# Graph attention kernel on eight cores: TensorE turns the normalised rows behind the second half of the weighting

**Profile.** One profiled execution on the slowest core, in us unless ns is written; L12 is line 12 of the kernel. 1 busy time (PEld: TensorE's weight loads), 2 busy tenths in 40 slices (PEclk: granted clock), 3 DMA queues, 4 the chain that ended last, 5 costly groups with the idle time before them and its releaser, 6 DMA issues.

```text
span 317.1 us, 6483 instructions; the slowest of 8 cores (312.9 to 317.1 us)
## 1 busy us (share of the span) xinstructions
PE 284.0 (90%) x2472; PEld 245.2 (77%) x2472; DVE 257.2 (81%) x561; ACT 200.2 (63%) x322; POOL 80.3 (25%) x90
## 2 busy tenths in 40 slices
PE   0599857978999999999999999988999999999696
PEld 0479747977999999999999999755566666677496
DVE  1886799999999999999999767696888888943661
ACT  1145667867777877678767784105669878696150
POOL 5224999700000000000000000050079900000400
PEclk9999987999999999999999999989999999999989
DMA  6977233777233431344000000000800000000000
GB/s 150 250 213 228 31 127 134 234 231 250 92 143 149 151 133 47 121 152 151 1 17 19 2 0 3 0 0 0 264 5 3 2 1 2 3 2 2 0 2 33
DMA packets 14162, 26.52 MB, mean 84 GB/s; under 512 B 3762, under 2 KB 11826, under 8 KB 12082
## 3 DMA queue, kind: packets, MB, share of 16 engines
q1 hardware_dynamic: 14132, 26.11, 26.3%
HBM read 25.85 MB, written 0.26 MB: 82 GB/s over the span
## 4 chain that ended last, share of the span: by engine, by line
PE 59%; DVE 22%; issue 11%; ACT 4%; DMA 2%; POOL 1%; DVEq 0%; ACTq 0%; POOLq 0%
PE pa L528 17%; PE pt L444 11%; PE pq L616 6%; PE pq L464 5%; PE pa L631 5%; PE pq L444 5%; DVE edge_mask L923 3%; PE pt L728 2%; PE pt L563 2%; DMA x_in_rows<-in_x 2%; PE pa L737 2%; DVE edge L937 2%; PE pa L597 1%; DVE bstats L963 1%; DVE ring L1031 1%
## 5 line engine op out<-in xcount | busy, mean ns | idle before, releaser
L528 PE MATMUL pa<-proj_a,weight_a 128*128 128x256 f32 x256 | 75.5, 295 | 2.6 <-issue 2.6
L528 PE MATMUL pa<-proj_a,weight_b 128*128 128x256 f32 x256 | 73.1, 285 | 0.0
L528 PE MATMUL pa<-proj_b,weight_a 128*128 128x256 f32 x256 | 73.0, 285 | 0.0
L528 PEld LDWEIGHTS pa<-proj_a,weight_a 128*128 128x128 f32 x256 | 49.6, 194 | 4.0 <-issue 4.0
L528 PEld LDWEIGHTS pa<-proj_b,weight_a 128*128 128x128 f32 x256 | 49.6, 194 | 0.0
L528 PEld LDWEIGHTS pa<-proj_a,weight_b 128*128 128x128 f32 x256 | 49.6, 194 | 0.0
L791 ACT CAST weight_a<-pq 128x1024 fp32r<-128x1024 f32 x32 | 32.5, 1017 | 22.2 <-PE pq L444 21.9
L402 POOL TENSOR_TENSOR brstd<-own_var,minus_half 128x1 f32<-128x1 f32 x16 | 8.9, 553 | 133.2 <-DVE own_var L974 133.2
L852 ACT ACTIVATE ring<-ring,least 128x1024 f32<-128x1024 f32 x32 | 37.1, 1158 | 7.3 <-DVE least L1031 7.3
L946 DVE TENSOR_TENSOR weight_b<-pq,weight_a 128x1024 fp32r<-128x1024 f32 x32 | 39.0, 1220 | 3.0 <-ACT weight_a L791 3.0
L937 DVE CUSTOM_DVE_ANT_0 edge<-s_row,edge_mask 128x2048 f32<-128x2048 f32 x16 | 38.6, 2415 | 1.1 <-ACT s_row L751 1.0
(11 more groups left out here) (164 smaller groups left out, 519.3 us busy)
## 6 DMA issues: line engine op xcount, KB each, us to landing
adj_in<-in_adj SPq DMA_DIRECT2D x16, 1024.0 KB, 6.4
x_in_rows<-in_x SPq DMA_DIRECT2D x4, 512.0 KB, 8.3
x_tile<-in_x SPq DMA_DIRECT2D x16, 128.0 KB, 3.1
w<-in_L_gnn_W SPq DMA_DIRECT2D x2, 1024.0 KB, 9.3
w<-in_L_gnn_W SPq DMA_DIRECT2D x1, 256.0 KB, 5.4
att<-in_L_gnn_attn SPq DMA_DIRECT2D x2, 128.0 KB, 6.1
target_rows<-in_L_gnn_h_target SPq DMA_DIRECT2D x1, 256.0 KB, 8.3
wk<-in_L_gnn_Wk SPq DMA_DIRECT2D x1, 256.0 KB, 2.9
```

What stands on the lines that cost most here:

```text
L528: last = pe.matmul(pa[:, t % 2, 0:D], weights[:, h, k * P:(k + 1) * P], rows[:, j, :], start=(j == 0 and i == 0), stop=(j == NT - 1 and i ...
```

**Timings so far.**

- time, median: 320.08 us
- the profiled execution: 318.92 us, its slowest core's span 317.1 us
- PE (TensorE) busy: 284.0 us, 90% of the span
- DVE (VectorE) busy: 257.2 us, 81%
- ACT (ScalarE) busy: 200.2 us, 63%

**Task.**

```python
h = maximum(layernorm(x), 0)
x = x + elu(softmax(where(adj > 0, leaky_relu(s1[:, None] + s2[None, :]), -9e15)) @ (h @ W))   # graph layer
h = maximum(layernorm(x), 0)                # "rows": normalised, then keys and values
k, v = layernorm(h) @ Wk + bk, layernorm(h) @ Wv + bv
# 8 heads: softmax(where(adj != 0, q k^T, -1e30)) @ v, then @ Wo, residual, layernorm
x = x + (ht + gelu(ht @ W1) @ W2)
```

**Change tried.** In each step TensorE issues `weigh(s-1, 1)` before `turn_rows(s-2)` and not behind it. No instruction is added or taken away, and the waits of both stay as they are; the loops of the other engines are unchanged.

```diff
             for s in B_STEPS:
                 turn_weights(s, 0)
+                weigh(s - 1, 1)
                 turn_rows(s - 2)
-                weigh(s - 1, 1)
                 turn_weights(s, 1)
                 weigh(s, 0)
```

**Effect.** The kernel now needs 1.2% less time.

The kernel with the change takes 315.53 us (median of 4 runs) against 320.02 us; the ratio is 0.988 with a 95% interval of 0.984 to 0.992. That is 2.5 to 5.3 us less. The ratio leaves out one execution of the kernel before, 343.46 us, in which cores ran at a lower granted clock.

A forecast was written before the change was run, and what follows sets the result against it. TensorE and VectorE were taken as nearly full, so only TensorE's idle time could be won: of 4.8 us of waits about 1 us stays, 2.2 us of the other 3.8 us goes; 320.1 - 2.2 = 317.9 us, range 316.2 to 320.0 us.

The forecast's parts named there:

- TensorE stops waiting for the normalised rows: Graph layer: the weighting's 24 matmuls run during TensorE's wait for normalised rows, 4.8 us in 7 waits; 2.2 us won.
- of the other 3.8 us I take a good half, 2.2 us: TensorE's 4.8 us of waits: about 1 us in the last turn stays; of the other 3.8 us, 2.2 us is won.
- 0.3 to 0.4 us: Even step: ScalarE's exponential starts earlier by the wait alone, 0.3 to 0.4 us, since it still waits for the 0.44 us turn.
- the halving: Graph layer: only 2.2 us of 3.8 us of waits is won, since VectorE becomes the limit next.
- VectorE has under 1 us of slack in a pair and becomes the limit next: Pair of steps in the graph layer: VectorE is busy 18.59 of 19.5 us, so it limits the gain to 2.2 us.
- The fear: Odd steps: ScalarE's copy waits for the whole weighting, delaying exponential and join 0.44 us in 8 steps; 323.6 us.

**Why the forecast had the right mechanism and too small a gain.**

**What was right.** The forecast was that TensorE stops waiting for the normalised rows in front of the weighting (the 24 matmuls that multiply half a tile's attention weights with the projected rows), and that this is a gain of 2.2 us. The mechanism is the one measured, but for one of its steps, below. TensorE's queue is worked off in order, so the wait of the turn for VectorE's normalising held back 24 matmuls that did not need it. The Trainium skill, "PSUM — Partial Sum Buffer", section "Engine vs sequencer instructions", says that matmuls start and complete in program order; by that, all 24 stand behind the wait, and the trace agrees: before, the turn started when the rows were there, and the first of the 24 matmuls 0.19 us behind it (123.74 and 123.93). Behind them hung ScalarE's exponential and VectorE's join, the first step on the way to the next normalising: a loop through three engines.

**The main cause, with its number.** In each even step VectorE stood idle for 0.57 us ahead of the join, since the exponential came late. With the weighting ahead of the turn this idle time is zero. A steady pair of steps takes 18.86 us and not 19.45 us, the gain is as large in each of six pairs, and the stretch from the first join to the last normalising takes 144.0 us and not 147.8 us, on every core. With the order of before and the normalising put 1.13 us earlier in VectorE's queue, the stretch is 145.0 us: the wait costs the time, not the order as such. With the new order in even steps alone it is 144.2 to 144.6 us, in odd steps alone 147.8 us as before: the even steps carry it.

**The step that missed: "of the other 3.8 us I take a good half, 2.2 us".** The graph layer became 3.8 us shorter, inside the 2.5 to 5.3 us by which the kernel did (4.5 us by the medians, 4.0 us when both kernels were run again). The sum took TensorE's waits for the rows in front of a weighting, 3.8 us (1.73 us in the first even step, 0.96 us in the first odd one, 0.28 us in each of four later even ones), and halved them. That the whole sum would have hit the 3.8 us is luck: the 0.96 us are worth nothing (with the new order in odd steps alone this wait is gone and the layer takes as long as before), and each of six even steps is worth about 0.6 us whatever its wait, 1.73 us in the first and none to be seen in the second. Two things were wrong.

First, TensorE's idle time is not what the loop loses; a steady pair shows 0.28 us of it (19.17 us busy of 19.45 us) and became 0.59 us shorter. Take one even step. Before, the turn of the weights started at 122.42, the turn of the rows at 123.74, the weighting at 123.93 and the exponential at 127.08; the weighting's first row before, then the same step after:

```profile
123.93 0.36 PE L528 MATMUL pa<-proj_a,weight_a 128*128 128x256 f32 x1
```
```profile
120.26 1.04 PE L444 MATMUL pq<-ident,edge 128*128 128x128 f32 x8
121.06 0.36 PE L528 MATMUL pa<-proj_a,weight_a 128*128 128x256 f32 x1
...
122.44 2.00 ACT L799 ACTIVATE edge<-edge,s 128x2048 f32<-128x2048 f32 x1
...
124.00 0.38 PE L444 MATMUL pt<-ident,bent 128*128 128x128 f32 x2
...
124.34 0.46 ACT L812 ACTIVATE bent<-pa,total_inv 128x256 f32<-128x256 f32 x1
```

The weighting starts 0.80 us behind the turn of the weights and not 1.51 us. Of these 0.71 us, 0.52 us is the wait, counted by starts, and 0.19 us the turn of the rows, which no longer stands ahead. The exponential gains 0.58 us (4.08 us behind the same start and not 4.66 us): the other 0.13 us are lost because it now follows directly on ScalarE's own work ahead of it (L799). The forecast had 0.3 to 0.4 us and held, as the description of the kernel does, that the exponential still waits for this turn. It does not: in the kernel, `after(act, E_turned, t - 1)` asks for the turn of the tile two before the one that is read, since `bent` has two buffers, and that turn was done a step earlier. TensorE's busy time in a pair fell from 19.17 to 18.77 us with 160 matmuls in both: part of what was counted as busy was waiting.

Second, the halving rested on "VectorE has under 1 us of slack in a pair and becomes the limit next". It does become the limit, which the kernel with 4 matmuls fewer in a pair shows: TensorE's busy time fell from 18.77 to 18.48 us and the pair stayed at 18.86 us. But the slack was there to be used: 0.91 us by busy times (19.50 less 18.59), 0.57 us by VectorE's one gap, ahead of the join. Of the 0.71 us that TensorE was freed by, the pair got 0.59 us, four fifths and not half. The gain was to be read from that gap, 0.49 us in the timeline and about 0.57 us by starts, in each of six pairs. These sum to 3.4 us; measured over the six pairs are 3.6 us.

**The rest of the forecast.** The fear was that ScalarE's copy of the turned pair, which now waits for the whole weighting, delays the exponential and the join by 0.44 us in each odd step, 3.5 us in all. With the new order in odd steps alone the stretch stayed at 147.6 to 147.8 us: no such loss. There the exponential of an odd step started 0.11 us later behind ScalarE's work ahead of it (2.47 us and not 2.36 us), and VectorE came to the join 1.02 us behind the exponential, where 0.51 us is enough.

**Which engine binds is not read from busy shares here.** After the change TensorE is busy 18.77 us of a pair and VectorE 18.45 us, and VectorE binds. The Trainium skill, "Perfetto Trace Analysis", section "Identifying the Most-Contended Engine", takes the engine with the highest occupancy as the most contended one, and judges TensorE's headroom by the busy share of the weight loads rather than of the matmuls. Here either one names TensorE (its weight loads take 18.56 us of the pair), and the measurement decides otherwise: VectorE's instructions follow each other without a gap, and the pair does not move with TensorE's work and does with VectorE's (with 0.12 us more on VectorE it took 18.99 us). ScalarE is close: in the even step of the changed kernel the join starts 0.52 us behind the exponential, about as soon as it can (0.51 us before). With 4 matmuls fewer in a pair it starts 0.64 us behind it, so there the exponential has 0.1 us to spare, and the pair is still 18.86 us.

**Still open.** With the order of before on TensorE, normalising earlier in VectorE's queue shortened the stretch by 2.8 us, but the time by 0.5 us, and together with the change the stretch by 2.9 us and the time by about 1 us. The rest was lost outside the stretch. In the profiled run of the first, the granted clock fell on all eight cores behind the stretch; but it did so in the first profiled run of the change too, so this alone does not tell them apart. What does is the mean clock over all executions (last section). Why it is lower with the early normalising was not found out.

**What to carry to other kernels.**

In a loop that runs through several engines, put behind a wait only what needs it: work whose inputs are ready belongs ahead of it in an in-order queue. Size the gain by the gap of the engine that is next to full, ahead of the instruction of it that waits on the loop, and by starts, not by the idle time of the engine whose queue is reordered. Once an engine has no gap, even swapping two of its own independent instructions costs time, if it sets a reader directly behind its writer.

**What the runs showed of the hardware.**

**The time behind the graph layer depends on TensorE's granted clock, core by core.** When the layer drains, TensorE pauses, and on some cores the granted clock then falls from 2.4 to 1.2 GHz for about 3.5 to 10 us. The pause does not tell which: in the profiled run before, TensorE was busy 0.65 and 0.34 us in two successive microseconds on core 0, whose clock stayed, and 0.62 and 0.36 us on core 5, whose clock fell over 2 us later. Some cores have a second drop near the end, at 292 to 302 us. The changed kernel once more, a core with neither and a core with both:

```profile
208.00:216.00 8.00, 7.26 (x47) 4.40 (x48) 6.20 (x18) 4.16 (x8) 0.00 (x0) 1.00 0.35 114
```

```profile
208.00:216.00 8.00, 7.33 (x31) 5.50 (x31) 4.30 (x14) 1.96 (x4) 0.00 (x0) 0.53 0.01 2
```

```profile
core 1: 316.6 us, clock 0.968
...
core 5: 308.6 us, clock 0.989
```

In these 8 us TensorE did 47 matmuls at full clock and 31 at a mean of 0.53 (the first core was 2.7 us further on in the program, so the two numbers are not of the same work). From the last normalising to the end it takes 106.9 us on core 5 and 112.2 us on core 1, with stretches of 144.1 us both; over all profiled runs this part is 106.7 us at the least and 113.4 us at the most, and 113.4 us were on the slowest core of the profiled execution of the change. Since the slowest of eight cores is timed, this lottery is as large as the gain.

**It may not be the same for every kernel.** The drop behind the stretch was on 4 of 8 cores in the profiled run before, on 8 and 5 in two runs of the change, on 5 and 6 with the new order in even or odd steps alone, on 8 with the early normalising in the old order, on 7 with both, on none in the run with less TensorE work: one execution says little. Over the 10 runs with the early normalising the cores' spans are 1.35 us shorter on average than before (314.8 against 316.1 us), half of what the stretch gained, at a mean clock of 0.975 against 0.980, and no core had a mean clock over 0.984, where 24 of 144 readings before had. The two sets of runs of the change have 311.9 us at 0.979 and 0.980, so there the stretch's gain arrived whole. Where in the program the early normalising loses clock more often is not shown, since only one execution of each is profiled.

**A VectorE instruction that reads what the one ahead of it wrote started 0.12 us later** than an independent one did (1.25 us against 1.13 us behind the start of a 1.22 us instruction; the reader also waits for the writer's semaphore, and only this pair was compared).
